# Gate logits carried as nine further columns of the token product and the output projection, with the best-of-eight search moved into the core loop

## The chip, the cores and the metric

The kernel runs on one core of one Trainium2 chip. The metric is the device time of one execution in microseconds (us), the median of several executions. Engine names: PE is TensorE, DVE is VectorE, ACT is ScalarE, POOL is GpSimd, SP is SyncE, which here only issues transfers.

## The reference

16 images (3 x 96 x 96) become 36 image tokens each, 16 texts give 128 tokens each; together 16 sequences of 164 tokens of width 192. Then follow one gated linear-attention block and one expert block. All is float32.

```python
h = concat([image_tokens(x), text_tokens(x_txt)], axis=1)         # 16 x 164 x 192
h = h + attn(_layernorm(h), ...)        # attn ends in attn_out @ Wproj + bproj
# expert block, with x = _layernorm(h):
v = jnp.clip(x @ v_w + v_b, -V_MAX, V_MAX)                        # one column
logits = x @ gate_w + gate_b                                      # eight columns
topv, topi = jax.lax.top_k(jax.nn.softmax(logits, axis=-1), K)    # K = 2 of 8
y = gelu(x @ w1[e] + b1[e]) @ w2[e] + b2[e]                       # for the two chosen
h = h + (weighted sum of the two y) + bk_scale * (feats(v) @ out_w + out_b)
```

The nine columns `[gate_w | v_w]` (192 x 9) are the "gate weights" below; each token's nine values are its logits.

## The kernel before

Tokens lie 128 to a slot, 24 slots: pair i of sequences has slots 3i and 3i+1 (text of the two) and 3i+2 (the image tokens of both). `h` holds 24 x 192 values on each of 128 partitions. The engines have separate instruction streams, in program order, joined by semaphores; the order within each stream is written out by hand. The stages are:

1. **Setup** (to about 73 us). SP loads patch weights and image windows, ACT's queue the constants and 12 small arrays (counted by `small_in`, L443 to L448). PE computes text rows (L768), patch sums (L796) and, ahead of the last two groups of them, the sums of squares (L792), then small products with the attention weights (L804 to L815), five filler products `keep_clock` (L818) and a turned bias (L821). DVE adds up the squares (L1192), then takes the row statistics of the text rows (L1196, L1199), waits for the sums of squares (L1202), and normalizes image rows in two groups (L1206 to L1230). POOL clears the arrays that the core will use, `p0[:, 0:zeroed]` (L388), after a wait for the sums of squares (L386).
2. **Projections** (to about 157 us). A loop over the 8 pairs (L875): per slot a `token_product` (192 value columns and 128 hidden columns, 320 in all, L848), per pair three query/key products (L858), with `take_values` on DVE (L1294: add the value bias, L1297; take the hidden part, L1300).
3. **Core** (to about 277 us), 32 steps, two for each sequence q = step/2. A step has `scores(n)` on PE (L926, L929), `masked_scores(n)` on DVE (L1342), `image_score_copy(n)` on ACT (L598) and `outputs(n)` on PE (L948, L953). Behind them, for an earlier sequence: `head_sums` (PE), `deviations` (ACT, L616), `head_scales` (DVE, L1369), `spread` (PE, L975), `wide_scales` (ACT, L622), `normed_outputs` (DVE, L1380), `project_text` and `project_images` (PE, L986, L993), `text_rows` and `image_rows` (DVE: residual L1388 or L1392, row statistics L1396, L1398). Per pair `token_deviations` (ACT, L626), `token_scales` (DVE, L1404, L1406) and three `token_norm` (ACT, L634) write the second normalized rows `x2`, which SP stores to HBM (L328, in pairs; the waits and issues of SP stand in one queue with the weight loads). From step 12 on, `token_transposes` (PE, L1011), `token_copy` (ACT, L642), `logits` (PE, L1023 and L1024) and `take_logits` (DVE, L1411) turn `x2` into logits.
4. **Routing** (to about 332 us). The transposes and logits of the last slots with fillers, the best eight of eight and their indices for each slot (`best`, L1414: L1417 and L1420; all 24 slots here), then one chain of small DVE instructions that ranks tokens by expert (L1482 to L1554). At L1536 DVE waits for all stores of `x2`, since what follows overwrites the place of `x2`; it then makes the `pick` masks (L1541 to L1546) for 48 PE products (L1080). SP's queue holds, in this order: the loads of `w2` (after the last scores, L333), of `b2` (L336), of `w1` (after the last projections, L339), and the stores of the last two pairs (L340).
5. **Experts**: 48 tiles of 128 rows (L1142), gathered and scattered by POOL's indirect transfers, then the sum and the output.

```python
            for i in range(PAIRS - 2):
                store_rows(i)
            sp.wait_ge(s["scores_done"], UNITS)
            sp.dma_start(w2, a["w2"]).then_inc(s["w2_in"], 16)
            ...
            sp.wait_ge(s["img_proj"], PAIRS)
            sp.dma_start(w1, a["w1"]).then_inc(s["w1_in"], 16)
            for i in range(PAIRS - 2, PAIRS):
                store_rows(i)
```

## Time and profile before

| what | us |
|---|---|
| median of 3 runs (lowest, highest) | 579.03 (577.67, 579.08) |
| the profiled execution, its device time | 579.36 |
| its span, first to last instruction | 577.3 |
| PE, DVE, ACT, POOL busy | 510.8, 353.8, 300.6, 154.2 |
| mean granted clock of PE, of full speed | 0.974 |

The busy times are sums over one execution. A chain of waits follows the work back from the last instruction; it has 64% of the span on PE and 19% on DVE. In the rows below, a timeline row has the start (us from the span's start), the duration, the engine, the line, the operation, output and inputs with their shapes, how many instructions are merged in it, and in brackets the idle time before and what ended it. On PE one float32 product shows as two records, so x2 is one product.

### The profile page before, as it was taken

Reading aid. Unit: us, or ns where it says so; the run is one execution under the profiler, and the core shown is the slowest. Engines: PE = TensorE matmul, PEld = TensorE weight load, DVE = VectorE, ACT = ScalarE, POOL = GpSimd, SP = SyncE. Lnnn points to the kernel's source line nnn. Section 1 sums busy time; section 2 is a strip of 40 time slices with the busy share of each in tenths; the row PEclk is TensorE's granted clock in tenths of the full one; section 3 lists DMA queues with packets and bytes.
Section 4 is the critical chain, followed back from the end, with each engine's and each line's share of the span. In section 5 each row is a group of like instructions: output and inputs, shape, how many; then the busy total and the mean of one; then the engine's idle time right before and its main releaser. Section 6 shows DMA issues by size and latency. Waiting matters only on the chain.

```text
span 577.3 us, 12279 instructions
## 1 busy us (share of the span) xinstructions
PE 510.8 (88%) x4030; PEld 422.8 (73%) x4031; DVE 353.8 (61%) x1118; ACT 300.6 (52%) x737; POOL 154.2 (27%) x125
## 2 busy tenths in 40 slices
PE   3999888888888899999988889999999999999930
PEld 3999744445456677777655789999999999999930
DVE  2988846666467777777569845545672555445513
ACT  0063245667664566555330256767767766666610
POOL 0031111212010000000000135555555555656430
PEclk9999979999999999999999999999999999999985
DMA  8982000000000000000791013322224322223229
GB/s 301 379 300 90 1 1 0 1 1 2 0 1 3 2 22 23 23 23 22 291 428 55 8 28 47 49 43 41 41 44 47 48 44 41 41 41 48 36 23 301
DMA packets 30490, 42.38 MB, mean 73 GB/s; under 512 B 6054, under 2 KB 25804, under 8 KB 29996
## 3 DMA queue, kind: packets, MB, share of 16 engines
q1 hardware_dynamic: 17736, 27.98, 13.6%
q0 software_dynamic: 9216, 9.44, 11.4%
q10 hardware_dynamic: 3498, 4.46, 2.3%
q8 instruction: 21, 0.34, 0.3%
q14 instruction: 19, 0.16, 0.1%
HBM read 29.99 MB, written 11.87 MB: 72 GB/s over the span
## 4 chain that ended last, share of the span: by engine, by line
PE 64%; DVE 19%; DMA 6%; issue 5%; ACT 4%; SPq 0%; ACTq 0%; DVEq 0%; POOLq 0%
PE bank L1138 16%; PE bank L1112 5%; PE scores_ps L1112 5%; PE bank L1116 3%; PE scores_ps L1116 3%; PE bank L848 3%; PE scores_ps L796 3%; PE scores_ps L926 3%; DMA planes<-place_a,place_c 3%; DVE arena L1342 2%; DVE arena L1171 2%; DMA arena<-in_wpatch_dram 2%; PE bank L753 2%; PE bank L986 2%; DMA arena<-planes 1%
## 5 line engine op out<-in xcount | busy, mean ns | idle before, releaser
L1138 PE MATMUL bank<-arena,vx 128*128 x576 | 106.2, 334 | 0.0
L433 POOL DMA_INDIRECT planes<-place_a,place_c x48 | 77.9, 1623 | 89.9 <-ACT place_a L732 70.2
L1138 PEld LDWEIGHTS bank<-arena,vx 128*128 128x128 f32 x576 | 92.3, 190 | 5.7
L702 ACT ACTIVATE arena<-arena 128x1158 f32 x48 | 56.0, 1169 | 61.6 <-ACT vx L714 35.2
L418 POOL DMA_INDIRECT rows<-x_rows,place_c x48 | 47.9, 997 | 94.8 <-DVE place_c L1568 80.4
L1746 DVE TENSOR_TENSOR place_a<-bank,place_a 128x192 f32<-128x192 f32 x48 | 17.2, 358 | 79.2 <-PE bank L1138 64.9
L714 ACT ACTIVATE vx<-scores_ps,arena 128x128 f32<-128x128 f32 x144 | 39.8, 376 | 17.0 <-PE scores_ps L1116 16.9
L714 ACT ACTIVATE vx<-bank,arena 128x128 f32<-128x128 f32 x144 | 39.8, 375 | 15.4 <-PE bank L1116 14.5
L1342 DVE TENSOR_TENSOR arena<-scores_ps,cst 128x876 f32<-128x876 f32 x32 | 34.1, 1067 | 6.8 <-PE scores_ps L929 6.3
L1112 PE MATMUL scores_ps<-vx,arena 128*128 128x128 f32 x288 | 36.1, 275 | 0.0
L1112 PE MATMUL bank<-vx,arena 128*128 128x128 f32 x288 | 36.1, 275 | 0.0
L848 PE MATMUL bank<-place_c,arena 128*128 128x320 f32 (+1 forms) x96 | 32.6, 502 | 3.2 <-DVE arena L1300 3.2
L753 PE MATMUL bank<-cst,ones 128*128 128x384 f32 x94 | 34.3, 497 | 0.0
L1112 PEld LDWEIGHTS bank<-vx,arena 128*128 128x128 f32 x288 | 34.1, 192 | 0.0
L1112 PEld LDWEIGHTS scores_ps<-vx,arena 128*128 128x128 f32 x288 | 34.0, 192 | 0.0
L1369 DVE RECIPROCAL arena<-arena 64x164 f32<-64x164 f32 x16 | 18.7, 1170 | 24.9 <-ACT arena L616 24.9
L407 POOL TENSOR_TENSOR rows<-vx,place_a 128x360 f32<-128x360 f32 x8 | 6.4, 802 | 100.7 <-PE bank L953 82.0
L400 POOL TENSOR_TENSOR h<-h,attn_bias 128x576 f32<-128x576 f32 x8 | 12.4, 1553 | 69.5 <-DVE arena L1265 69.5
L926 PE MATMUL scores_ps<-rows,arena 32*128 32x256 f32 x192 | 22.6, 423 | 8.5 <-ACT arena L598 6.3
L1711 DVE COPY vx<-scores_ps 64x128 f32<-64x128 f32 x96 | 28.2, 294 | 1.4
L598 ACT ACTIVATE arena<-scores_ps 128x384 f32<-128x384 f32 x32 | 15.7, 490 | 23.4 <-DVE arena L1342 23.4
L1709 DVE COPY vx<-scores_ps 128x128 f32<-128x128 f32 x48 | 14.0, 292 | 22.6 <-issue 17.4
(301 smaller groups left out, 1079.3 us busy)
## 6 DMA issues: line engine op xcount, KB each, us to landing
arena<-in_w_dram SPq DMA_DIRECT2D x1, 4632.0 KB, 22.4
arena<-in_xwin_dram SPq DMA_DIRECT2D x2, 2304.0 KB, 29.6
arena<-in_w_dram SPq DMA_DIRECT2D x1, 4608.0 KB, 15.0
arena<-in_wpatch_dram SPq DMA_DIRECT2D x5, 864.0 KB, 13.6
planes<-zero SPq DMA_DIRECT2D x1, 2688.0 KB, 9.0
x_rows<-rows SPq DMA_DIRECT2D x8, 288.0 KB, 2.5
arena<-planes SPq DMA_DIRECT2D x4, 576.0 KB, 6.4
cst<-in_consts_dram ACTq DMA_DIRECT2D x1, 1050.0 KB, 10.5
```

The source lines that it names most:

```text
L418: pool.indirect_dma_start(out=xg[:, t % AHEAD, :], out_offset=None, in_=x2_rows, in_offset=bass.IndirectOffsetOnAxis(ap=from_row[:, t:t + ...
L433: pool.indirect_dma_start(out=planes, out_offset=bass.IndirectOffsetOnAxis(ap=to_row[:, t:t + 1].bitcast(U32), axis=0), in_=y2[:, t % 4, : ...
L702: A.activation(w1s[:, w, :], w1[:, ds(e * W1C, W1C)], ACT.Copy).then_inc(s["w1_copied"], 1)
L714: ins = A.activation(hT[:, w, 128 * c:128 * (c + 1)], bank[1 + 2 * w + c % 2][:, 128 * (c // 2):128 * (c // 2 + 1)], ACT.Gelu_apprx_tanh, ...
L753: nc.tensor.matmul(at[:, 0:384], ones[:, :], cst[:, 0:384], start=True, stop=True)
L848: ins = nc.tensor.matmul(bank[4 + n % 2][:, 0:TW], lhsT, wtok[at, f, :], start=late is None, stop=late is not None)
L926: nc.tensor.matmul(bank[r][:, 0:2 * NT], qk[at, 2 + c, q * L + NI:(q + 1) * L], qm[at, w, c, b].rearrange("p k n -> p (k n)"), start=True, ...
L1112: nc.tensor.matmul(bank[1 + 2 * w + c % 2][:, 128 * (c // 2):128 * (c // 2 + 1)], w1s[:, w, 128 * c:128 * (c + 1)], xgT[:, w, 0:128], star ...
L1116: last = nc.tensor.matmul(bank[1 + 2 * w + c % 2][:, 128 * (c // 2):128 * (c // 2 + 1)], w1s[lo:lo + 64, w, col:col + 128], xgT[lo:lo + 64 ...
L1138: last = nc.tensor.matmul(bank[5 + w][:, 0:D], hT[:, w, 128 * c:128 * (c + 1)], w2[:, c, ds(e0 * D, D)], start=c == 0, stop=c == FC - 1)
L1342: V.tensor_tensor(S[:, n % 2, :, 0:wide], scores_ps[:, :].rearrange("p (r n) -> p r n", r=STRIPS)[:, :, 0:wide], C("mask").unsqueeze(1).to ...
L1711: last = V.tensor_copy(xgT[lo:lo + 64, j % 2, 128:256], bank[0][64:128, 128:256])
```

## The change

- The token product and the output projection get nine further columns each. With W the nine gate columns less their column mean (`wtok[..., TW:TX]`), the product of the normalized row with W, scaled back by the row's deviation, is the gate part of `h`; `Wproj @ W` and `bproj @ W` (eight products of nine columns or fewer in setup, with the column sums) are the gate part of the attention output. `hx` (24 x 201) holds `h` and, beside it, the nine values; the residual adds of the core update both.
- `take_values` gets one DVE instruction on nine columns; `token_scales` gets three (the logits of a pair: the nine values times the second row scale, plus `gate_b`).
- `token_transposes`, `token_copy`, `logits` and `take_logits` go, on PE, ACT and DVE, with the fillers between them regrouped.
- `best` runs per pair: pairs 0 to 5 at steps 10, 14, ..., 30, right behind `token_scales`, the last two behind the loop.
- POOL's clear of `p0[:, 0:zeroed]` loses its wait for the sums of squares.
- Setup gets three more small transfers on ACT's queue (`wproj_t`, `bproj_t`, `gate_b`; 14 counted instead of 12), and that of `gate_w` moves forward; also two ACT copies of the products.

```diff
+DX = D + NE + 1
+TX = TW + NE + 1
...
-        h = sb("h", [128, SLOTS, D])
+        hx = sb("hx", [128, SLOTS, DX])
+        h = hx[:, :, 0:D]
...
             pool.wait_ge(s["squares_folded"], 2 * (NK - 1))
-            pool.wait_ge(s["square_sums"], 1)
             pool.wait_ge(s["text_psum"], PAIRS)
             P.memset(p0[:, 0:zeroed], 0.0).then_inc(s["rows_cleared"], 1)
...
+            act.wait_ge(s["gate_products"], 1)
+            nc.scalar.activation(wp[:, :, D:DX], bank[7][:, 416:416 + GRP * (NE + 1)].rearrange("p (g n) -> p g n", g=GRP), ACT.Copy)
+            nc.scalar.activation(bproj[:, D:DX], bank[7][:, 440:440 + NE + 1], ACT.Copy).then_inc(s["gate_columns_ready"], 1)
...
+            pe.wait_ge(s["gate_in"], 16)
+            for f, rows_ in enumerate((128, 64)):
+                last = nc.tensor.matmul(bank[6][:, 400:400 + NE + 1], ones[0:rows_, :], gw[0:rows_, f, :], start=f == 0, stop=f == 1)
+            last.then_inc(s["gate_sums"], 1)
...
+                    pe.wait_ge(s["small_in"], 16 * SMALL)
+                    pe.wait_ge(s["gate_weights_ready"], 1)
+                    for c in range(GRP + 1):
+                        for f, rows_ in enumerate((128, 64)):
+                            lhsT = (wproj_t[0:rows_, f, 128 * c:128 * (c + 1)] if c < GRP
+                                    else bproj_t[0:rows_, f:f + 1].to_broadcast([rows_, 128]))
+                            at = 416 + (NE + 1) * c if c < GRP else 440
+                            last = nc.tensor.matmul(bank[7][:, at:at + NE + 1], lhsT, wtok[0:rows_, f, TW:TX],
+                                                    start=f == 0, stop=f == 1)
+                    last.then_inc(s["gate_products"], 1)
...
-                ins = nc.tensor.matmul(bank[4 + n % 2][:, 0:TW], lhsT, wtok[at, f, :], start=late is None, stop=late is not None)
+                ins = nc.tensor.matmul(bank[4 + n % 2][:, 0:TX], lhsT, wtok[at, f, :], start=late is None, stop=late is not None)
...
-                    last = nc.tensor.matmul(bank[7][:, 0:D], oT[:, g, :], wp[:, g, :], start=g == 0, stop=g == GRP - 1)
+                    last = nc.tensor.matmul(bank[7][:, 0:DX], oT[:, g, :], wp[:, g, :], start=g == 0, stop=g == GRP - 1)
-                    last = nc.tensor.matmul(bank[5][:, 0:D], oTimg[:, i % 2, g, :], wp[:, g, :], start=g == 0, stop=g == GRP - 1)
+                    last = nc.tensor.matmul(bank[5][:, 0:DX], oTimg[:, i % 2, g, :], wp[:, g, :], start=g == 0, stop=g == GRP - 1)
...
-            def token_transposes(g):
...
-            def logits(g):
...
-                    if step >= 12:
-                        token_transposes(m - 6)
                 else:
-                    if step >= 13:
-                        logits(m - 6)
                     if m >= 2:
                         project_text(m - 2)
                     if step % 4 == 3 and step >= 7:
...
             keep_clock(bank[1], 1)
             head_sums(B - 1)
             project_text(B - 2)
-            token_transposes(LATE)
-            keep_clock(bank[1], 3)
+            keep_clock(bank[1], 4)
             spread(B - 1)
-            logits(LATE)
+            keep_clock(bank[1], 1)
             project_text(B - 1)
             project_images(PAIRS - 1)
-            for g in range(LATE + 1, 2 * PAIRS):
-                token_transposes(g)
-                keep_clock(bank[3], 1)
-                logits(g)
-                keep_clock(bank[3], 2)
+            keep_clock(bank[3], 7)
...
+            dve.wait_ge(s["gate_in"], 16)
+            dve.wait_ge(s["gate_sums"], 1)
+            V.scalar_tensor_tensor(wtok[:, :, TW:TX], bank[6][:, 400:400 + NE + 1].unsqueeze(1).to_broadcast([128, 2, NE + 1]),
+                                   -1.0 / D, gw[:, :, :], ALU.mult, ALU.add).then_inc(s["gate_weights_ready"], 1)
...
+            V.tensor_tensor(ln[:, 6, :], ln[:, 3, :], ln[:, 0, :], ALU.mult)
+                V.scalar_tensor_tensor(hx[:, n, D:DX], bank[4 + n % 2][:, TW:TX], ln[:, 6, n:n + 1], attn_bias[:, D:DX], ALU.mult, ALU.add)
...
+                for n in range(3 * i, 3 * i + 3):
+                    ch.done(V.scalar_tensor_tensor(lg[:, n, :], hx[:, n, D:DX], ln[:, 1, n:n + 1], gate_b[:, :], ALU.mult, ALU.add))
+                ch.sync()
...
+                        best(3 * (step // 4 - 2), 3 * (step // 4 - 1))
...
-            take_logits(LATE - 1)
             head_scales(B - 1)
             text_rows(B - 2)
             token_scales(PAIRS - 2)
             normed_outputs(B - 1)
-            take_logits(LATE)
-            text_rows(B - 1)
-            image_rows(PAIRS - 1)
-            take_logits(LATE + 1)
-            token_scales(PAIRS - 1)
             ch.done(V.memset(vsel[:, :, :], 0.0))
             ch.done(V.tensor_copy(beforeb[:, :], C("before")))
             ch.done(V.memset(onesb[:, :], 1.0))
-            ch.sync()
-            take_logits(LATE + 2)
-            dve.wait_ge(s["logit_taken"], LATE + 2)
-            best(0, 3 * (PAIRS - 2))
-            for g in range(LATE + 3, 2 * PAIRS):
-                take_logits(g)
-            dve.wait_ge(s["logit_taken"], 2 * PAIRS)
-            best(3 * (PAIRS - 2), SLOTS)
+            text_rows(B - 1)
+            image_rows(PAIRS - 1)
+            best(3 * (PAIRS - 2), 3 * (PAIRS - 1))
+            token_scales(PAIRS - 1)
+            best(3 * (PAIRS - 1), SLOTS)
```

## Rows read from the trace of the kernel before

**Rows 1.** The stages table: us, busy (x instructions) by engine, PE clock, DMA share, GB/s

```profile
72.50:73.00 0.50, 0.00 (x0) 0.00 (x0) 0.40 (x2) 0.49 (x2) 0.00 (x0) 0.65 0.00 0
...
285.00:299.00 14.00, 13.93 (x69) 8.95 (x68) 6.40 (x69) 4.78 (x10) 0.00 (x0) 1.00 1.00 428
```

**Rows 2.** Timeline of setup, three rows of POOL, DVE and PE

```profile
55.36 3.94 POOL L388 MEMSET rows<- 128x4608 f32 x1 [20.04 <-PE bank L792]
56.19 3.14 DVE L1213 TENSOR_SCALAR arena<-arena 128x6 f32<-128x6 f32 x1
...
71.51 0.68 PE L821 MATMUL bank<-cst,bvc 96*128 96x96 f32 x4 [2.03 <-DVE bvc L1246]
```

**Rows 3.** Timeline of PE: the first logits of step 13 and what follows them

```profile
204.27 0.39 PE L1023 MATMUL bank<-gw,rows 96*128 96x9 f32 x2
...
205.18 0.90 PE L986 MATMUL bank<-wp,arena 128*128 128x192 f32 x4
```

**Rows 4.** Timeline: a row statistic of DVE beside an instruction of POOL

```profile
248.05 0.36 DVE L1396 BATCH_NORM_STATS2 st<-h 128x6 f32<-128x192 f32 x1
248.09 0.80 POOL L407 TENSOR_TENSOR rows<-vx,place_a 128x360 f32<-128x360 f32 x1 [14.07 <-PE bank L953]
```

**Rows 5.** Chain of waits (start, us, what) in the projections and at core step 0

```profile
71.32 0.07 DVE bqk L1245
...
75.46 3.50 PE bank L848 x8
...
105.68 0.21 DVE arena L1300
...
160.65 0.50 DVE rows L1423
```

**Rows 6.** Timeline of PE: its longest wait in the second pair of the projections

```profile
84.20 0.40 PE L871 MATMUL bank<-wb,arena 128*128 128x60 f32 x2 [1.35 <-DVE place_a L1314]
```

**Rows 7.** Chain of waits in the core: masked scores of steps 6, 10, 18, 22; L616 of step 7

```profile
180.87 1.08 DVE arena L1342
...
185.54 0.40 ACT arena L616
...
194.62 1.08 DVE arena L1342
...
223.91 1.08 DVE arena L1342
...
238.78 1.08 DVE arena L1342
```

**Rows 8.** Timeline of DVE and ACT in step 23

```profile
241.58 1.07 DVE L1342 TENSOR_TENSOR arena<-scores_ps,cst 128x876 f32<-128x876 f32 x1
...
242.68 0.49 ACT L598 ACTIVATE arena<-scores_ps 128x384 f32<-128x384 f32 x1 [0.92 <-DVE arena L1342]
```

**Rows 9.** Timeline behind the core: DVE's chain and the issues of SP's queue

```profile
278.21 0.49 SPq L333 DMA_DIRECT2D arena<-in_w_dram  x1
...
285.06 0.33 SPq L339 DMA_DIRECT2D arena<-in_w_dram  x1
285.44 5.82 SPq L328 DMA_DIRECT2D x_rows<-rows  x2
...
286.00 0.18 DVE L1398 BATCH_NORM_AGGREGATE mv<-st 128x2 f32<-128x6 f32 x1
...
299.04 0.51 DVE L1417 MAX8 arena<-arena 128x8 f32<-128x8 f32 x6
...
300.54 0.20 DVE L1482 TENSOR_TENSOR wk<-arena 128x24 f32<-128x24 f32 x1
...
309.90 0.76 DVE L1541 TENSOR_TENSOR rows<-place_b,cst 128x576 f32<-128x576 f32 x1
```

**Rows 10.** Transfers by line: size and us from issue to landing (288 to 310 us, page)

```profile
x_rows<-rows SPq DMA_DIRECT2D x1, 288.0 KB, 18.2
...
arena<-in_w_dram SPq DMA_DIRECT2D x1, 4632.0 KB, 22.4
```

More of the change, by code:

```diff
@@ L212, in early_fusion_block @@
         temp = sb("temp", [128, 2])
[L213 removed]
+        wp = sb("wp", [128, GRP, DX])
         mnwb = sb("mnwb", [128, 2])
@@ L304, in early_fusion_block @@
         block = ctx.enter_context(nc.Block())
-        SMALL = 12
+        SMALL = 14
         TEXT_BANK = (4, 5, 0, 1, 2, 4, 5, 3)
@@ L400, in _ @@
                 P.tensor_tensor(h[:, 3 * i:3 * i + 3, :], h[:, 3 * i:3 * i + 3, :],
-                                attn_bias[:, :].unsqueeze(1).to_broadcast([128, 3, D]), ALU.add).then_inc(s["bias_added"], 1)
+                                attn_bias[:, 0:D].unsqueeze(1).to_broadcast([128, 3, D]), ALU.add).then_inc(s["bias_added"], 1)
             for i in range(PAIRS):
@@ L476, in _ @@
                 nc.scalar.activation(wtok[:, f, 0:D], bank[4][:, D * f:D * (f + 1)], ACT.Copy, scale=lnwb[:, f:f + 1])
-            nc.scalar.activation(wp[:, :, :].rearrange("p g n -> p (g n)"), bank[7][:, 0:GRP * D], ACT.Copy)
+            nc.scalar.activation(wp[:, :, :].rearrange("p g n -> p (g n)"), bank[7][:, 0:GRP * DX], ACT.Copy)
             nc.scalar.activation(vtok[:, 0:1], eps_t[:, :], ACT.Tanh)
@@ L801, in _ @@
             pe.wait_ge(s["small_in"], 16 * SMALL)
-            for at, width, col in ((0, 128, 200), (128, 128, 201), (256, 128, 202), (4 * DH, DH, 204), (5 * DH, DH, 205)):
+            for at, width, col in ((0, 128, 210), (128, 128, 211), (256, 128, 212), (4 * DH, DH, 214), (5 * DH, DH, 215)):
                 for f, rows_ in enumerate((128, 64)):
@@ L809, in _ @@
                                             C("turn", DH)[:, 0:DH], start=True, stop=True)
+            pe.wait_ge(s["gate_columns_ready"], 1)
             for g in range(GRP):
-                last = nc.tensor.matmul(bank[6][:, 0:D], mnwb[:, 1:2].to_broadcast([128, 128]), wp[:, g, :],
+                last = nc.tensor.matmul(bank[6][:, 0:DX], mnwb[:, 1:2].to_broadcast([128, 128]), wp[:, g, :],
                                         start=g == 0, stop=g == GRP - 1)
@@ L814, in _ @@
             for g in range(GRP):
-                last = nc.tensor.matmul(bank[7][:, D * g:D * (g + 1)], turn_w, wp[:, g, :], start=True, stop=True)
+                last = nc.tensor.matmul(bank[7][:, DX * g:DX * (g + 1)], turn_w, wp[:, g, :], start=True, stop=True)
             last.then_inc(s["attn_bias_sums"], 1)
@@ L1034, in _ @@
                         spread(m - 2)
-                    if step >= 12:
-                        token_transposes(m - 6)
-                else:
-                    if step >= 13:
-                        logits(m - 6)
+                else:
                     if m >= 2:
@@ L1447, in _ @@
                         text_rows(m - 3)
-                    if step >= 14:
-                        take_logits(m - 7)
                     if step % 4 == 2 and step >= 10:
                         token_scales(step // 4 - 2)
+                        best(3 * (step // 4 - 2), 3 * (step // 4 - 1))
                 else:
@@ L1473, in _ @@
             ch.done(V.memset(onesb[:, :], 1.0))
-            ch.sync()
-            take_logits(LATE + 2)
-            dve.wait_ge(s["logit_taken"], LATE + 2)
-            best(0, 3 * (PAIRS - 2))
-            for g in range(LATE + 3, 2 * PAIRS):
-                take_logits(g)
-            dve.wait_ge(s["logit_taken"], 2 * PAIRS)
-            best(3 * (PAIRS - 2), SLOTS)
+            text_rows(B - 1)
[3 more added lines that the diff above has]
+            best(3 * (PAIRS - 1), SLOTS)
             V.tensor_tensor(wk[:, 0, :], m8[:, :, 1], m8[:, :, 0], ALU.subtract).then_inc(s["gap_ready"], 1)
```

92 lines of the change are left out of this document (21 added, 71 removed).

## Prediction

> **What bounds the kernel now.** I read four views: the stages, for who is busy where; the chain of waits, for the end of each stage; the timeline of one period of the core and of the routing's start, on all engines; and the transfers. The expert tiles are one unbroken chain on PE that the change leaves alone, so I look for time ahead of them only. In 285 to 299 us PE is busy 13.93 of 14 us, but largely with fillers, and the transfer engines have a share of 1.00 [rows 1]: the loads of expert weights run just where the change cuts work. That is the main thing to see. In setup, DVE is what PE waits for: a small DVE instruction takes 3.14 us beside POOL's clear, and L821 follows 2.03 us of idle PE [rows 2]. The core is a ring of DVE, ACT and PE, one turn of it per step.
>
> **Setup.** The clear started at 55.36, behind the sums of squares; L1213 at 56.19 ended with it, at 59.33. Without the wait it can start once the squares are added up, about 49.2, and ends near 53.2. DVE's path then gives back 3.0 us. PE pays: eight products of nine columns ahead of L821. Four such took 204.27 to 205.18, 0.23 each [rows 3], so 1.84; the four wider products add 9/192 of 0.45, 0.02 each. PE was free at 71.51 - 2.03 = 69.48, and now is at 69.48 + 1.84 + 0.08 = 71.4. DVE's part is ready near 71.5 - 3.0 + 0.5 (the two sums ahead of the patch sums) + 0.1 = 69.1. So PE takes over as the bound, and of 3.0 us 0.1 is left. **Term: -0.1.** The bounds are -2.4 (PE's additions hidden after all) and +1. The ACT queue issues two transfers more in the crowded part; its squares have over 3 us of cover there, from DVE's own earlier work. ACT gets a wait for the gate products, which end near 57.0, ahead of its square root for the image rows; DVE is then in the six instructions of L1217 until 59, so the wait and the two copies are covered, by little.
>
> Will the moved clear stall DVE elsewhere? It would lie beside row statistics. The one pair of rows that shows such a neighbour has L1396 at its usual 0.36 beside a POOL instruction [rows 4], so I take nothing. The Trainium skill's page "SBUF — State Buffer" (section "SBUF: two separate sides") says that a GpSimd instruction and a VectorE one in a two-port mode exclude each other for the whole instruction. L1213 agrees; whether a row statistic belongs to that kind the page does not say, and were it so, the moved clear would give back its gain. That is a rival below.
>
> **PE's clock.** After the 2.03 us of idle and another of over 1 us, PE's clock fell to 1.2 GHz: in 72.5 to 73.0 it was 0.65 in the mean, and at half until 79. Eight records of L848 took 3.50 us there; half of that at 2.4 GHz [rows 1, 5]. With PE busy until 72.0, the first idle is gone, and the one left is about 1.2 us. A wait of 1.35 us at 84.20 did not lower the clock [rows 6]. So I take the fall as gone: 1.75 us for L848 and 0.25 for the transposes ahead of it. **Term: -2.0** (0 to -2.4).
>
> **Projections.** `take_values` gets a nine-column instruction ahead of L1300. Its price lies between 0.07, the step from L1245 to L1246 (3 columns), and 0.21, L1300's piece of the chain (128 columns) [rows 5]; nine is nearest to three: 0.08. The chain goes through two of the three slots of a pair, so 16 x 0.08 = 1.3, and wider products add about 0.06 per pair, 0.5. **Term: +1.8** (+1.2 to +5).
>
> **Core.** At step 0 the 0.50 us clear of one partition (L1423) on the chain goes [rows 5]: **-0.4**, since a table load follows on ACT. The natural experiment is in the trace: from step 6 to 10, with no logits yet, the masked scores are 194.62 - 180.87 = 13.75 us apart; from 18 to 22, with them, 14.87 [rows 7]. PE's relief alone would be worth 1.12 per four steps. But three logits instructions and `best` for a pair come between `token_scales` and the masked scores of step 4k+3, which DVE starts the moment it is free: in step 23 at 241.58, 2.80 after those of step 22 [rows 7, 8]. `best` for six slots took 300.54 - 299.04 = 1.50 [rows 9], so about 0.85 for three; the logits instructions 0.27, less 0.10 for a copy that goes: the masked scores start 1.02 later, at 3.82. From there it is 1.10 to L598 [rows 8], and 0.38 to L616 (its 0.49, less what the two overlap): 5.30. In the period without logits L616 came at 185.54 - 180.87 = 4.67, released by PE. So 0.63 comes onto the ring: 13.75 + 0.63, and 0.02 for wider products, is 14.40, a gain of 0.47. Four periods (14 to 30) gain it. The two from 10 to 18 took 223.91 - 194.62 = 29.29 together, so that from 10 to 14, partly without logits, took 14.42 and gains nothing. At step 31 the block costs 0.25 more than the logits saved. **Term: -4 x 0.47 + 0.25 = -1.65** (-4.5 to +1: all of PE's 1.12 kept, or the block wholly on the ring).
>
> **Routing.** Before, the last row statistic ended at 286.2 and L1482 started at 300.54, behind transposes and logits of 11 slots. Now `best` of one pair (0.85), `token_scales` (0.35), three logits (0.35) and `best` (0.85) stand between: L1482 at 288.5, 12.0 us earlier, and DVE would reach L1536 at 297.9. There it waits for the stores of `x2`. They stand in SP's queue behind `w1`, issued at 285.06 and landed 22.4 us later, at 307.5; the last store was issued by 291.26 and landed 18.2 after its issue, at 309.1 to 309.5, hardly ahead of L1541 at 309.90 [rows 9, 10]. Nothing in this line moves ahead of the core's end: `w2` is issued at 278.21, when ACT has written row slot 17, `w1` behind the last projection, and the engines are then at a share of 1.00. PE's last projections keep their place, since a fourth filler fills the gap of the transposes. So the cover of the twelve microseconds is the load of the weights, and L1541 moves by the slack only. **Term: -0.6** (-0.4 to -0.8; -12 if the stores were free). PE idles some 12 us ahead of L1080 and starts at 1.2 GHz; its last quarter comes 11 us later, so nothing is added (0 to +0.5).
>
> **Sum.** -0.1 - 2.0 + 1.8 - 0.4 - 1.65 - 0.6 = -2.95 against 579.36, the profiled execution's time: 576.4. It lies 0.33 above the median of the runs, 579.03, so the median would be 576.1.
>
> **Rivals.**
> 1. The clock falls all the same. For it: 1.2 us of idle and the short waits behind it remain. Against: the row at 84.20. The sum loses 2.0: 578.1. Chance 0.25.
> 2. The stores don't hold DVE, because they or `w1` land faster. L1541 moves up by up to 12.0 instead of 0.6: 564.7. Against: the share of 1.00, and the stores' 18.2 us where a lone one is short. Chance 0.06.
> 3. The clear stalls the row statistics (the page's rule, if it covers them). Each is short, but the clear lasts 3.94, so DVE comes to L1246 at 73.0; PE waits 1.6 more and idles as before, so the clock falls too: 576.1 + 1.6 + 2.0 = 579.7. Against: the pair of rows 4. Chance 0.05.
> 4. Slower: the nine-column instruction in `take_values` costs its neighbour's full 0.28 to 0.30 in every slot, and holds back L1300, whose signal releases the hidden transposes and the next token product. 24 x 0.30 = 7.2 in place of 1.3: 576.1 + 5.9 = 582.0. It decides from 0.27 on. For it: every projection period is one chain; against: the 0.07 step. Chance 0.07.
> 5. PE's gain in the core comes whole, because the block on DVE finds cover (13.75 per period): 576.1 - 3.0 = 573.1. Chance 0.10.
>
> **The numbers.** The forecast has 0.47; its own range is 574.8 to 577.3. The range to give reaches down to rival 5 and up over rivals 1 and 3: 573.2 to 579.7; it leaves out rivals 2 and 4 and the outer tails. A measurement of this kernel tells 0.3% from no change, 1.7 us. Faster (below 577.3): most of the forecast, rivals 2 and 5, a little of rival 1: 0.63. Same: rivals 1 and 3 and the forecast's upper tail: 0.29. Slower: 0.08.
>
> **What would show it.** Right: L388 starts near 49 and L1213 takes 0.2; PE goes from the fillers into L821 without idle; no fall of the clock near 72; masked scores of steps 14 and 18 14.4 apart; L1482 about 12 us closer to the core's end, and DVE idle for about 11 us ahead of L1541, on a transfer of `x2`. The core's end moves by 2.3 us. Wrong: L1541 following L1533 at once; a period of 13.75 or of over 14.9; a projection period over 9.6 us where it is 9.3.

## The result, and the profile after

The changed kernel takes 584.27 us (median of 6, 582.05 to 585.80) against 578.74 us (median of 6) of the kernel before beside it: ratio 1.0093, interval [1.0070, 1.0115]. It is slower by 5.5 us, where 576.1 was forecast, in a range of 573.2 to 579.7. The profiled execution took 585.39 us, its span is 583.4 us (before 577.3), PE's mean granted clock 0.960 (before 0.974).

Where the time came from is read by laying the starts of the same instruction in both traces side by side. The lines have moved: L821 is L827 after, L1300 is L1268, L1342 is L1310, L1398 is L1366, L1541 is L1494, L1138 is L1100. The turned bias is taken at its first weight load on PE; the product itself starts there too before (71.51), and at 75.10 after.

| milestone | before | after | difference |
|---|---|---|---|
| turned bias on PE (L821) | 71.51 | 74.78 | +3.27 |
| hidden part of slot 0 (L1300) | 79.75 | 83.15 | +3.40 |
| the same, slot 2 | 86.95 | 89.32 | +2.37 |
| the same, slot 23 | 156.11 | 160.75 | +4.64 |
| masked scores, step 0 (L1342) | 159.26 | 163.91 | +4.65 |
| masked scores, step 31 | 270.68 | 275.82 | +5.14 |
| first list step (L1541) | 309.90 | 313.51 | +3.61 |
| first product with w2 (L1138) | 339.08 | 344.28 | +5.20 |
| the last one | 553.12 | 558.85 | +5.73 |

**Setup.** The chain of waits after, between 53 and 83 us (start, us, what); it is now PE's where it was DVE's [rows 2]:

```profile
55.63 1.81 PE bank L797 x12
...
57.44 7.77 PE bank L801 x36
...
71.97 2.45 PE bank L744 x8
...
78.78 3.50 PE bank L854 x8
```

The six gate products took 1.81. The 36 records of patch products behind them took 7.84 in the timeline, where the same ones took 6.15 before:

```profile
55.02 6.15 PE L796 MATMUL bank<-arena 128*128 128x193 f32 x36
...
57.37 7.84 PE L801 MATMUL bank<-arena 128*128 128x193 f32 x36
```

The stages of the kernel after tell why (window; its length; busy time (instructions) of PE, PEld, DVE, ACT, POOL; PE's granted clock; DMA share; GB/s):

```profile
56.00:63.00 7.00, 7.00 (x34) 6.89 (x34) 6.33 (x26) 1.84 (x4) 0.00 (x0) 0.76 0.00 0
63.00:73.00 10.00, 10.00 (x54) 9.45 (x53) 6.04 (x34) 1.92 (x6) 0.00 (x0) 0.83 0.01 2
73.00:84.00 11.00, 9.18 (x33) 4.72 (x33) 3.25 (x14) 3.79 (x11) 1.33 (x1) 0.84 0.01 1
```

PE was busy for all 17 us of the first two windows, and its clock fell to 1.2 GHz all the same, from 58.3 to 61.7 and from 68.6 to 72.0, and a third time from 78.8 to 82.2. Before, it was at half only from 72.7 to 79.5 [rows 1].

**Clears.** Timeline rows of DVE and POOL: the row statistics before, the same ones beside the moved clear after, then core step 0 before and after (start, duration, engine, line, what):

```profile
49.15 4.25 DVE L1196 BATCH_NORM_STATS2 st<-h 128x6 f32<-128x192 f32 x16
...
49.15 4.25 DVE L1162 BATCH_NORM_STATS2 st<-hx 128x6 f32<-128x192 f32 x16
49.34 3.94 POOL L391 MEMSET rows<- 128x4608 f32 x1 [14.18 <-DVE rows L1158]
...
160.57 1.57 POOL L407 TENSOR_TENSOR rows<-vx,place_a 128x360 f32<-128x360 f32 x2 [18.72 <-DVE place_a L1292]
...
161.17 1.60 DVE L1360 TENSOR_TENSOR rows<-vx,place_a 36x90 f32<-36x90 f32 x4
...
165.22 1.56 POOL L410 TENSOR_TENSOR rows<-vx,place_a 128x360 f32<-128x360 f32 x2 [19.30 <-DVE place_a L1259]
165.24 2.17 DVE L1328 TENSOR_TENSOR rows<-vx,place_a 36x90 f32<-36x90 f32 x4
```

The sixteen row statistics take 4.25 beside the clear, and 4.25 in the kernel before, without it. At step 0, where the one-partition clear of 0.48 is gone, the four instructions of `image_values` start 0.6 sooner behind the masked scores and take 2.17 where they took 1.60: POOL runs two of 0.8 there, and the first of DVE's, on 36 partitions, now takes 0.88 and ends 0.1 behind POOL's first (166.12 and 166.02). The second takes 0.75 and ends 0.1 behind POOL's second (166.88 and 166.78); the last two take 0.25 each, with POOL idle. Before, the clear had stood beside POOL's first, and only the second of DVE's was held in full (0.76).

**Core.** Chain of waits, one period: masked scores of step 14 (the first row), the block for a pair, masked scores of step 15, `deviations`, masked scores of step 18:

```profile
213.92 0.51 DVE arena L1310
...
216.61 0.42 DVE arena L1376 x3
...
217.06 0.32 DVE arena L1382 x3
...
217.48 0.44 DVE arena L1385 x3
...
217.94 1.08 DVE arena L1310
...
219.44 0.39 ACT arena L623
...
228.51 0.51 DVE arena L1310
```

The period is 14.59 (before 14.87 [rows 7]). From step 14 to 15 there are 4.02 us, where 2.78 stood.

**Routing and experts.** Chain of waits behind the core:

```profile
291.35 1.43 ACT rows L640 x3
292.80 20.59 DMA x_rows<-rows
...
313.51 0.77 DVE rows L1494
...
337.97 2.24 PE scores_ps L1074 x12
340.21 1.59 PE scores_ps L1078 x12
```

DVE was ready for the list steps at 302.1 and waited 11.44 for the stores. The last two rows are the first products of the experts. In the kernel before they took less:

```profile
334.37 1.34 PE scores_ps L1112 x12
335.71 0.87 PE scores_ps L1116 x12
```

PE's clock was at half from 338.2 to 341.6 after; before, it was at full speed there.

### The profile page after: what moved, and what is told of

Read it like the earlier page. It is cut to its first block, busy times and chain, and to the rows that moved or that the text cites. A ratio compares the mean times of both kernels' runs of the same rounds, so it can differ in the third digit from the quotient of the medians.

```text
span 583.4 us, 11967 instructions
## 1 busy us (share of the span) xinstructions
PE 498.2 (85%) x3890; PEld 412.3 (71%) x3891; DVE 357.0 (61%) x1151; ACT 293.0 (50%) x723; POOL 153.2 (26%) x125
## 3 DMA queue, kind: packets, MB, share of 16 engines
q0 software_dynamic: 9216, 9.44, 11.1%
## 4 chain that ended last, share of the span: by engine, by line
PE 50%; DVE 22%; DMA 13%; issue 8%; ACT 5%; SPq 0%; ACTq 0%; POOL 0%; DVEq 0%; POOLq 0%
PE bank L1100 14%; DMA planes<-place_a,place_c 5%; PE scores_ps L1074 5%; DVE arena L1310 5%; PE bank L1074 5%; DMA x_rows<-rows 4%; PE bank L854 3%; PE scores_ps L1078 3%; PE scores_ps L801 3%; PE bank L1078 3%; DVE arena L1133 2%; DMA arena<-in_wpatch_dram 2%; DVE arena L1337 2%; DMA arena<-planes 1%; PE bank L801 1%
## 5 line engine op out<-in xcount | busy, mean ns | idle before, releaser
L1100 PE MATMUL bank<-arena,vx 128*128 x576 | 106.2, 334 | 0.0
L436 POOL DMA_INDIRECT planes<-place_a,place_c x48 | 77.6, 1616 | 92.9 <-ACT place_a L723 56.2
L1100 PEld LDWEIGHTS bank<-arena,vx 128*128 128x128 f32 x576 | 92.3, 190 | 5.7
L705 ACT ACTIVATE vx<-scores_ps,arena 128x128 f32<-128x128 f32 x144 | 39.7, 374 | 18.9 <-PE scores_ps L1078 18.2
L1310 DVE TENSOR_TENSOR arena<-scores_ps,cst 128x876 f32<-128x876 f32 x32 | 34.1, 1064 | 6.9 <-PE scores_ps L935 6.5
L854 PE MATMUL bank<-place_c,arena 128*128 128x329 f32 (+1 forms) x96 | 33.0, 508 | 4.1 <-DVE arena L1268 4.1
L403 POOL TENSOR_TENSOR hx<-hx,attn_bias 128x576 f32<-128x576 f32 x8 | 11.9, 1483 | 80.1 <-DVE arena L1232 80.1
L932 PEld LDWEIGHTS scores_ps<-rows,arena 32*128 32x128 f32 x192 | 10.5, 183 | 24.5 <-issue 12.4
```

What stands on the lines that cost most here:

```text
L436: pool.indirect_dma_start(out=planes, out_offset=bass.IndirectOffsetOnAxis(ap=to_row[:, t:t + 1].bitcast(U32), axis=0), in_=y2[:, t % 4, : ...
L705: ins = A.activation(hT[:, w, 128 * c:128 * (c + 1)], bank[1 + 2 * w + c % 2][:, 128 * (c // 2):128 * (c // 2 + 1)], ACT.Gelu_apprx_tanh, ...
L854: ins = nc.tensor.matmul(bank[4 + n % 2][:, 0:TX], lhsT, wtok[at, f, :], start=late is None, stop=late is not None)
L932: nc.tensor.matmul(bank[r][:, 0:2 * NT], qk[at, 2 + c, q * L + NI:(q + 1) * L], qm[at, w, c, b].rearrange("p k n -> p (k n)"), start=True, ...
L1100: last = nc.tensor.matmul(bank[5 + w][:, 0:D], hT[:, w, 128 * c:128 * (c + 1)], w2[:, c, ds(e0 * D, D)], start=c == 0, stop=c == FC - 1)
L1310: V.tensor_tensor(S[:, n % 2, :, 0:wide], scores_ps[:, :].rearrange("p (r n) -> p r n", r=STRIPS)[:, :, 0:wide], C("mask").unsqueeze(1).to ...
```

## Experiments

Seventeen kernels ran. Each result is the median, its ratio to the kernel before that ran beside it, and the ratio's 95% interval; these medians of the kernel before were 578.6 to 579.2. "Half clock" below is the time at 1.2 GHz ahead of 85 us in the profiled execution; "first fall" is where it begins.

**1. The clear alone** (on the kernel before).

```diff
-            pool.wait_ge(s["square_sums"], 1)
```

> The kernel before, with POOL's clear no longer waiting for the sums of squares, and nothing else of the change. Theory N (narrow products lower PE's clock): without the gate products the clock stays up until 72 at least, the transposed bias (before: 71.51) starts near 69.6, and the fall at 72.5 either stays (gain 2.0 us) or goes (gain 4 us): 575 to 577 us. Rival C (the earlier clear, with row statistics and PE beside it, is what changes the clock): a stretch at half clock shows before 65 us as in the changed kernel, and the gain is below 1 us.

577.70 us, ratio 0.9994 [0.9975, 1.0013]. The turned bias started at 70.65, slot 2 came 1.76 earlier, and so did the list steps (1.80). The clock did not stay up to 72: it fell at 64.6 and again at 74.8. Windows as above:

```profile
56.00:63.00 7.00, 7.00 (x47) 6.90 (x45) 6.83 (x30) 1.59 (x2) 0.00 (x0) 1.00 0.00 0
63.00:73.00 10.00, 8.78 (x39) 7.10 (x38) 5.95 (x29) 3.51 (x8) 0.00 (x0) 0.83 0.01 2
```

By the letter this is rival C. But before_stores_first (9 below), whose setup is exactly that of the kernel before, had its fall at 63.1 as well. So the place of the fall varies from one execution of the same setup to another, and the earlier clear is not needed for it. That fall came with no idle time of PE ahead of it; its windows:

```profile
56.00:63.00 7.00, 7.00 (x47) 6.90 (x45) 6.89 (x14) 1.59 (x2) 3.60 (x4) 1.00 0.00 0
63.00:70.00 7.00, 7.00 (x25) 6.33 (x26) 6.24 (x32) 0.61 (x2) 0.00 (x0) 0.51 0.00 0
```

**2. Stand-ins for the gate products** (on 1; operands that are there already, into columns that nobody reads).

```diff
                     last.then_inc(s["square_sums"], 1)
+                    for n in range(6):
+                        nc.tensor.matmul(bank[7][:, 416 + 9 * n:425 + 9 * n], xss[:, 128 * n:128 * (n + 1)], ones[0:KP, 0:9], ...)
```

> As clear_alone, with six products of nine columns added behind the sums of squares, on data that is there already and into columns that nobody reads, in the place where the changed kernel has its gate products. Theory N: the clock now falls near 58 us and again before 72, as in the changed kernel; the transposed bias starts 1.8 us (the products) plus 1.7 to 3.4 us (the stretches at half clock) later than in clear_alone, total 2 to 5 us above clear_alone. Rival C: the same clock as clear_alone. Rival P (only the products' own time counts): 1.8 us above clear_alone, no further stretch at half clock.

581.84 us, 1.0050 [1.0023, 1.0076]. First fall at 64.7, not at 58; turned bias 2.78 later than in 1, slot 2 1.74 later; the clock also fell at the first expert tiles (334.3 to 337.7; the first product with w2 is 3.36 later than in 1). Half clock is 6.8, as in 1. Theory N failed here. In the setup rival P is nearest: slot 2 came later by about the 1.8 us of the products, and no half clock was added.

**3. Gate products spread** (on the changed kernel: one after each of six patch products; ACT's copies behind its square roots).

> The changed kernel, with its six gate products issued one by one between the patch products of 193 columns, and ACT's two copies of them moved behind its square roots. Theory N: without a solid stretch of narrow products the fall near 58 us goes, those at 68 and 78 may stay: the transposed bias (after: 74.78) starts 1.7 us earlier, or 3.4 to 5 us earlier if all go; 579 to 583 us. Rival (the falls have another cause): three stretches at half clock as in the changed kernel, and at most 0.5 us gained, since the weight loads hide behind the wide products.

582.22 us (581.65 to 587.45), 1.0066 [1.0039, 1.0094]. A miss: first fall at 57.3, half clock 13.7 us, turned bias at 76.56, 1.8 later than in the changed kernel. With single wide products between the gate products the clock falls as in the changed kernel.

**4. Products late** (behind the one-column records of the biases; ACT's copies behind its square roots).

> The changed kernel with the six gate products moved from behind the sums of squares to behind the one-column records of the query and value biases, with ACT's copies of them behind its square roots. Theory N (the narrow stretch at 53 to 57 us brings the fall at 57): no stretch at half clock begins before 62; one or two follow at 64 to 75, behind the now longer narrow stretch of 4.5 us; time at half clock before 85 us 6.8 instead of 10.2; the transposed bias 0 to 1.7 us earlier, 582 to 584 us. Rival (something else in the change, such as the gate sums ahead of 50 us): the first fall at 56 to 59 all the same.

584.65 us, 1.0113 [1.0074, 1.0152]. The clock behaved as theory N has it: first fall at 66.9, half clock 6.8. Against the changed kernel the turned bias came 1.4 earlier, at 73.37, and the list steps 1.2 earlier. The first row is the window that was at 0.76:

```profile
56.00:63.00 7.00, 7.00 (x45) 6.94 (x45) 6.79 (x30) 1.59 (x2) 0.00 (x0) 1.00 0.00 0
63.00:73.00 10.00, 10.00 (x48) 8.77 (x49) 5.66 (x33) 3.51 (x9) 0.00 (x0) 0.83 0.01 2
```

The median of four executions doesn't show the 1.2 us.

**5. Twelve stand-ins, and stand-ins with the gate sums.** As 2 with `range(12)`; as 2 with two products of nine columns behind the text products.

> The kernel before with the earlier clear and twelve stand-in products of nine columns behind the sums of squares (clear_and_narrow had six). Theory N: with 3.6 us of narrow products behind 1.7 us of one-column ones the first fall begins at 56 to 61 us, and the time at half clock before 85 us is 10 us: 585 to 587 us. Rival (narrow products are not the cause): first fall at 63 or later, 6.8 us at half clock, and only the products' 1.8 us on top of clear_and_narrow: 583.5 us.

584.92 us, 1.0111 [1.0079, 1.0142]; first fall at 55.4, half clock 13.7:

```profile
54.84 4.80 PE L795 MATMUL bank<-ones,rows 128*128 128x9 f32 x24
...
56.00:63.00 7.00, 7.00 (x29) 7.00 (x29) 6.62 (x27) 1.59 (x2) 0.00 (x0) 0.50 0.00 0
```

The first row is the timeline of the twelve stand-ins, the second the window as above. The number and the place of the fall are what theory N forecast, and yet the twelve can't have brought it: it came about 0.5 us after the first of them started, when PE had done nothing that it does not do in clear_and_narrow, whose fall came at 64.7. So this early fall is one more sign of how much its place varies. What the run can show is that PE stayed at half clock for 10.2 us on end.

> As clear_and_narrow, with a stand-in for the gate sums (two products of nine columns behind the text products, ahead of the patch products). Theory G (the gate sums matter too, as the only other narrow work that the change adds to PE): the first fall at 56 to 59 as in the changed kernel. Theory N alone: as clear_and_narrow, 64.7, or either by chance; 581 to 582 us.

582.00 us, 1.0052 [1.0034, 1.0070]; first fall at 65.5, half clock 6.8: the gate sums are not it.

**6. Stand-ins with the shapes of the gate products** (on 1).

```diff
+                    for c in range(3):
+                        for f, rows_ in enumerate((128, 64)):
+                            lhsT = (xss[0:rows_, ...] if c < 2 else ones[0:rows_, f:f + 1].to_broadcast([rows_, 128]))
+                            nc.tensor.matmul(bank[7][:, 416 + 9 * c:425 + 9 * c], lhsT, ones[0:rows_, 0:9], start=f == 0, stop=f == 1)
```

> The kernel before with the earlier clear and six stand-in products with the shapes of the gate products: three pairs with 128 and 64 rows, the last pair with a spread-out column as stationary operand. Theory H (with half of the products on 64 rows, PE counts as less busy): the first fall at 56 to 59 us, 10.2 us at half clock, 583 us. Rival (the shapes don't matter, and what differs is the data or the rest of the change): first fall at 64 to 66 as in clear_and_narrow, 6.8 us at half clock, 582 us.

583.31 us, 1.0077 [1.0052, 1.0102]. The three stretches of the changed kernel are there, at 57.8, 68.0 and 78.3:

```profile
56.00:63.00 7.00, 7.00 (x33) 6.93 (x34) 6.73 (x28) 1.58 (x2) 0.00 (x0) 0.76 0.00 0
63.00:73.00 10.00, 10.00 (x53) 9.17 (x52) 5.00 (x25) 2.54 (x7) 0.00 (x0) 0.83 0.01 2
73.00:84.00 11.00, 9.52 (x39) 5.19 (x38) 4.54 (x17) 3.79 (x12) 1.41 (x2) 0.84 0.00 1
```

All profiles of the setup together:

| narrow work at 53 to 57 us | kernels | first fall | half clock |
|---|---|---|---|
| sums of squares | before, before_stores_first, clear_alone | 72.7, 63.1, 64.6 | 6.8 each |
| and the gate products later | products_late | 66.9 | 6.8 |
| and six stand-ins on 128 rows | clear_and_narrow, narrow_sums | 64.7, 65.5 | 6.8 each |
| and six on 128 and 64 rows | narrow_rows | 57.8 | 10.2 |
| and twelve on 128 rows | narrow_twice | 55.4 | 13.7 |
| and the gate products | the changed kernel and six variants | 56.2 to 58.5 | 10.2 (4 of 7) or 13.7 |

The six variants are products_spread, stores_first, fillers_out, best_in_gaps, best_at_end and values_last. The eight profiles with products on 128 and 64 rows in that place all fell at 56.2 to 58.5; of the seven others only narrow_twice fell ahead of 63.

narrow_rows differs from clear_and_narrow in three traits: half of its products are on 64 rows, the last two have a spread-out operand, and they add up in pairs. Its six products also took longer (54.97 to 56.85, against 54.86 to 56.20). The run does not tell these apart.

**7. The fillers** of PE ahead of the turned bias: taken out; moved (one behind the sums of squares, one behind the gate products, three between the one-column records); moved and doubled.

```diff
             pe.wait_ge(s["ivar_ready"], 1)
-            keep_clock(bank[3], 5)
```

> The changed kernel without the five fillers of PE ahead of the transposed bias. Theory B (PE is now the bound of the setup, and the fillers that used to fill its idle time lie on the path): the transposed bias starts at about 72.4 instead of 74.78, 2.4 us less, and the slot-2 values of the projections come as much earlier: 581 to 582 us. Rival (PE's clock pays for it, since the idle time comes back): one more or a longer stretch at half clock, gain under 1 us.

581.90 us, 1.0057 [1.0036, 1.0077]; turned bias at 72.41, 2.37 earlier, as theory B has it: with PE as the bound, its fillers are on the path. Half clock is 10.2, as in the changed kernel.

> The changed kernel with the same five fillers taken from ahead of the transposed bias and put one by one behind the sums of squares, behind the gate products, and three between the twenty one-column records of the query and value biases: PE's work is the same. Theory N (stretches of narrow products bring the clock down): with wide products between them the falls near 58 and 68 us go, PE gets 3.4 us back there and up to 1.7 at 79: the transposed bias near 71.4, 578 to 581 us. Rival (the falls have another cause): three stretches at half clock as before, the transposed bias within 0.5 us of 74.8, 584 us.

580.89 us (578.91 to 585.04), 1.0051 [1.0010, 1.0092]. The profiled execution, one of the faster ones (579.39), had no fall ahead of 300 us. The mean granted clock was 0.965 to 0.968 in five of the six executions and 0.956 in the slowest, so not every execution was so. Turned bias at 72.26, and the eight records of L854 (there L858) take 1.91 where they took 3.50. Chain of waits and windows:

```profile
76.05 1.91 PE bank L858 x8
```

```profile
56.00:63.00 7.00, 7.00 (x42) 6.47 (x42) 5.69 (x23) 1.84 (x4) 0.00 (x0) 1.00 0.00 0
63.00:73.00 10.00, 9.54 (x57) 8.13 (x55) 6.63 (x36) 2.00 (x6) 0.00 (x0) 1.00 0.01 2
```

> The changed kernel with ten fillers, two in each of the five places where fillers_moved has one. Theory N: more wide products between the narrow ones and no fall before 72; the fillers cost 5 x 0.33 = 1.65 us over fillers_moved, and the runs lie closer together: 580 to 582 us. Rival: falls as in the changed kernel, 584 us or more.

584.79 us, 1.0101 [1.0069, 1.0134]. No fall ahead of 79.8, but each added filler costs 0.65 on this chain (one takes 0.75 to 0.84, two take 1.40 to 1.49), not the 0.33 that the expectation took: the turned bias came at 75.59, 3.33 later than in fillers_moved. The same places with one filler each had one fall (76.3) in three_edits and falls at 57.4 and 77.9 in four_edits, half clock 3.4 and 10.2. So wide products between narrow ones don't rule the fall out; in three of these four profiles there was less of it than in any of the seven without them.

**8. The core's block**: in DVE's gaps (`best_in_gaps`: logits and maxima behind the masked scores of step 4k+3, indices in step 4k+5), or in one piece behind the core (`best_at_end`).

```diff
-                        best(3 * (step // 4 - 2), 3 * (step // 4 - 1))
...
                 else:
+                    if step % 4 == 3 and step >= 11:
+                        pair_logits(step // 4 - 2)
+                        best_values(3 * (step // 4 - 2), 3 * (step // 4 - 1))
+                    if step % 4 == 1 and step >= 13:
+                        best_places(3 * (step // 4 - 3), 3 * (step // 4 - 2))
```

> The changed kernel with the logits and the best-of-eight of a pair taken out of step 4k+2 and put where DVE is idle behind masked scores: logits and maxima in step 4k+3, the indices in step 4k+5. Theory R (the block of 1.25 us is on the ring and costs the core its gain): the masked scores of steps 14 and 18 are 13.8 to 14.0 us apart instead of 14.60, step 31 comes 1.2 us earlier, and the whole gains 3 to 4 us: 580 to 581 us. Rival (PE or ACT takes over at once): period 14.3 or more, gain under 1.5 us.

579.42 us, 1.0027 [1.0003, 1.0051]. From the masked scores of step 14 to those of step 18 there are 13.95 us:

```profile
213.25 1.08 DVE arena L1310
...
227.20 1.08 DVE arena L1310
```

From step 0 to 31 it takes 107.24 instead of 111.91, so theory R holds.

> The changed kernel with best-of-eight for pairs 0 to 6 back in one piece behind the core, the logits staying in step 4k+2. Theory R: the ring loses the 0.83 us of the block, so the period is 13.8 us and the core's end 3.5 us earlier; the 4.5 us that the block takes behind the core lie in DVE's 11.4 us wait for the stores and cost nothing: 580.5 us. Rival (the wait of DVE for the stores ends by the engines, not by the core's end): the first list step stays at 313.5 and nothing is gained.

580.49 us, 1.0031 [1.0015, 1.0048]. Period 13.83, core 107.22; setup was 1.66 later in this execution, and the first list step still 3.03 earlier (310.48). The search of 21 slots behind the core lay in DVE's wait for the stores and cost nothing. Theory R holds here too.

**9. The stores ahead of w1**, in the changed kernel and in the kernel before.

```diff
+            for i in range(PAIRS - 2, PAIRS):
+                store_rows(i)
             sp.dma_start(w1, a["w1"]).then_inc(s["w1_in"], 16)
-            for i in range(PAIRS - 2, PAIRS):
-                store_rows(i)
```

> The changed kernel, with the last two stores of x2 put ahead of the load of w1 in SP's queue. Theory S (the stores stand behind w1 in the queue, and DVE waits for them): they land near 300 us, as soon as w2 and b2 are in, DVE is free at 302.1 and goes on at once, so the first of the four list steps starts near 302.2 instead of 313.5: 11 us less, 573 us; with PE not idle for 13 us the fall of the clock at the first expert tiles may go too (1.6 us more). Rival B (the engines' bandwidth, not the order, holds the stores): they land at 309 or later, and 4 us or less is gained. Rival W (w1 then comes too late): ACT's first copy of weights waits for w1, and the gain stops at 5 us.

573.15 us (571.84 to 575.04), 0.9899 [0.9871, 0.9926]: 11.1 less than the changed kernel, with the first list step 10.08 earlier in the profile. Chain of waits, and the issues of SP:

```profile
293.69 9.62 DMA x_rows<-rows
...
303.43 0.77 DVE rows L1494
```

```profile
289.94 4.12 SPq L332 DMA_DIRECT2D x_rows<-rows  x2
294.12 0.48 SPq L345 DMA_DIRECT2D arena<-in_w_dram  x1
```

The stores took 9.62 behind `w2` and `b2`, in place of 20.59 behind `w1` too, and DVE sat idle for 0.46 us only ahead of the first list step. Theory S holds.

> The kernel before with the last two stores of x2 ahead of the load of w1. Theory S: there DVE reaches the list steps at 309.90 only, when the stores have landed (309.1 to 309.5), so the order is worth nothing without the change: within 0.5 us of the kernel before. Rival (the order is worth something by itself): 2 us or more less.

579.42 us, 1.0008 [0.9993, 1.0022]: as theory S has it, the order is worth nothing there.

**10. The nine-column instruction last in each slot.**

> The changed kernel with the nine-column instruction of each row slot moved behind the one whose signal releases the hidden transposes (that signal is split off). Theory V (0.14 us per slot lie on the chain of DVE wherever they stand, since DVE's instructions of a pair follow each other without a gap): slot-2 to slot-20 values stay 58.70 us apart, within 0.3. Rival (only the signal's delay counts): 56.72 us as in the kernel before, 2 us less in all.

586.23 us, 1.0115 [1.0086, 1.0145]. Slots 2 to 20 are 58.68 apart (58.70 in the changed kernel): its 0.14 lie on DVE's chain wherever it stands, as theory V has it. The median is 2 us above the changed kernel's; in the profile half clock is 13.7, and slot 2 came 1.35 later.

**11. Together.** three_edits: fillers moved, best in gaps, stores ahead of `b2` and `w1`. four_edits: also two fillers behind each of the first three list groups and three between the first transposes of the experts.

> The changed kernel with the fillers of the setup moved between narrow products, the best-of-eight in DVE's gaps, and the stores of x2 ahead of the loads of b2 and w1. If the three gains are separate they add up from the changed kernel's 584.3: 3.4 (fillers_moved), 4.9 (best_in_gaps), 11.1 (stores_first): 565 us. If the stores (behind w2, 15 us after its issue) become the end of the list steps' wait, the first list step starts 0.5 to 2 us after DVE gets there: 566 to 567 us. Should the falls of the clock return elsewhere, 567 to 569 us.

566.09 us (564.86 to 569.32), 0.9791 [0.9763, 0.9820]. It beats both kernels, the one before by 12.6 us and the changed one by 18.2 us. Its first list step is at 295.36, directly behind DVE's own chain:

```profile
293.97 0.56 DVE pos L1497
...
295.36 0.77 DVE rows L1512
```

> As three_edits, with two fillers of PE behind each of the first three list groups and three between the first two transposes of the expert tiles, in idle time of PE. If the falls of the clock at the first expert tiles come from the gaps and the 96-column products ahead of them, they go: 1.6 us less than three_edits in those executions that have the fall, 564 us. If not, the same as three_edits; should the fillers be on the path, up to 1 us more.

569.17 us, 0.9818 [0.9792, 0.9843]: no gain. three_edits had no fall at the expert tiles in its profile either. The first list step already came 2.83 later, behind a setup with more half clock (10.2 against 3.4). From the first to the last of the 48 list products it took 16.2 us instead of 14.0: the first twelve took 4.50 instead of 2.92, in a stretch at half clock (303.2 to 306.6), and the groups behind them came 3.97 apart instead of 3.80, with the fillers between.

## Why the prediction was wrong

- **Setup, term -0.1.** PE took over as the bound, as forecast. The turned bias was forecast at 71.4 and came at 74.78. PE lost 3.4 us in two stretches at half clock, together 6.8 us. Its additions were a little under-sized as well: the forecast had 1.84 for eight products at 0.23 each, but the six gate products alone took 1.81, 0.30 each (0.29 in fillers_moved), and PE reached the sums of squares about 0.5 later behind the other two. The row statistics were not slowed by the clear, so rival 3 is out. The Trainium skill's page "SBUF — State Buffer" (section "SBUF: two separate sides") left open whether they are of the kind that a GpSimd instruction shuts out; here they are not.
- **PE's clock, term -2.0. This is the step that failed most**: "So I take the fall as gone", reasoned from idle time, the only thing that I had looked for ahead of a fall. The idle time did go, PE was busy from 56 to 75.7, and three stretches at half clock (10.2 us) came in the place of one (6.8 us). The premise did not even hold for the kernel before: in before_stores_first, with the same setup, the clock fell at 63.1, with no idle time of PE in 56 to 70 us; that the one profile I had read showed the fall behind idle time was chance. What precedes the first fall of the changed kernel is a stretch of products of one and of nine columns, half of the latter on 64 rows. Stand-ins of those shapes bring the same three stretches, products_late without them has its first fall at 66.9 and 6.8 us at half clock, and none of the four profiles with nothing but the sums of squares in that place fell ahead of 63. The early fall of narrow_twice does not count for this, as shown above. Rival 1 allowed for the one old fall (578.1), not for new ones. The third stretch (78.8 to 82.2) lies on the eight records of L854, which took 3.50 as before, so nothing of the 2.0 us was gained. Against the forecast the two setup terms are worse by 3.4 and 2.1.
- **1.0 us came back unforeseen** between slots 0 and 2. Before, L1309 started at 82.42, behind POOL's second bias add (L400, 82.10), and took 1.45 beside it. In the changed kernel it started at 85.58, just ahead of that add (85.64), and took 0.50. In stores_first, fillers_doubled and products_spread the gain is not there (slots 0 to 2: 7.41 or 7.42 instead of 6.17). In stores_first the same instruction started at 85.36, just behind POOL's add (85.34), and took 1.67. So it is luck of two starts.
- **Projections, term +1.8.** Slots 2 to 23 lost 2.27: the nine-column instruction costs 0.14 on the chain, not 0.08, near the middle of the bounds that I had set (0.07 and 0.21). A size. Rival 4 (0.27 and more) is out.
- **Core step 0, term -0.4: nothing.** The clear had been covering DVE's wait beside POOL's instruction, as the rows above show; I had taken the 0.50 off the chain without looking at what POOL does just then. The same page and section of the Trainium skill says that a VectorE instruction with two SBUF inputs is shut out while a GpSimd one that reads SBUF runs; this one has two and so has POOL's, and the trace agrees (0.88 until POOL's first had ended, 0.75 until its second had). L1309 above is of the same kind.
- **Core, term -1.65: +0.5.** The mechanism was right and the block too small: 1.23 to 1.26 us instead of 1.02, so the period is 14.6, not 14.4, and without the search 13.83. Of the 2.15 us of the miss, 0.66 come from the steps 14 to 30 and 0.18 from those from 10 to 14. The larger part, 1.23, is step 31, where the block cost 1.48 with nothing given back, and I had set 0.25. (The term itself adds up to -1.63, not -1.65, and rival 5's 3.0 to 2.85; neither matters.) Rival 5 (13.75) was out for the change, and is nearly what the two moved versions reach.
- **Routing, term -0.6: right.** DVE waited 11.4 us for the stores (forecast about 11), which landed 20.6 after the last rows were ready, and the order of SP's queue is shown to be the cause. From step 31 to the first list step 1.53 us came back, 0.9 more than the term: `w1` was issued 13.24 behind the masked scores of step 31 instead of 14.38, so 1.14 of the core's loss came back there, and from that issue to the first list step it took 24.45 instead of 24.84, the slack that the term stood for. Rival 2 was out as the change stood; three lines of SP's queue make it true.
- **Experts, not in the sum.** +2.4 us from the first list step on: 1.6 from the fall at 338.2, 0.5 between the first and the last product with w2, and 0.3 behind them; these last two were not followed further. I had written that the low clock adds nothing (0 to +0.5), looking at L1080 only.

Added up against the forecast: 3.4 + 2.1 (clock) - 1.0 + 0.5 (projections) + 0.4 (clear) + 2.15 (core) - 0.9 (behind it) + 2.4 (experts) = 9.0, from -2.95 to +6.03.

**Open**: whether PE's clock falls at the first expert tiles. It did in eleven of the eighteen profiles in which PE's work there is unchanged (before and after among them), and no run here shows what decides it; the only trial of wide products there is four_edits. Nor do the runs say which trait of narrow_rows counts, the 64 rows, the spread-out operand, the adding up in pairs or the longer time: one kernel, one profile. That the stretches at half clock follow from the shapes of PE's products rests on single profiles of each kernel. All eight with those shapes and no fillers between agree, but the place of a fall varies by 9 us between profiles with the same work ahead of it (55.4 and 64.7, 72.7 and 63.1).

## What to carry to other kernels

- Where a change takes work off one engine and puts it on another that is busy, look at what kind of work that engine does around it. An engine at 100% busy is not one at full clock: read the granted clock window by window, and treat every new stretch of narrow products as a candidate for a fall.
- When an engine becomes the bound, its fillers become cost: take them out first.
- An early finish is worth what the wait behind it allows. Before shortening a chain, look at which queue its last wait stands in; here three lines of order were worth 11 us with the change and nothing without it.

## What was not expected of the hardware

- PE's clock fell to 1.2 GHz in stretches without any idle time: 58.3 to 61.7 us with PE busy for the whole of 56 to 63.
- The same setup gives the fall at different places in different executions (72.7 and 63.1). This is probably part of why the times of one kernel lie up to 6 us apart: the slowest execution of fillers_moved (585.04) had the lowest mean clock, 0.956, and that of products_spread (587.45) had 0.954 against 0.960 to 0.965. Other executions were not profiled.
- A DVE instruction on 36 partitions took 0.88 beside POOL's tensor product, where the median of its 32 is 0.25, while row statistics beside POOL's 3.94 us clear kept their 0.34.
